# Attention with row-paired score matmuls: the last round of a block behind the V products, and another order ahead of the first block

**Trace summary.** The page is one execution under the profiler, slowest core; times in us unless marked ns, Lnnn a source line. Parts: engine busy times, 40 slices in busy tenths (PEclk is TensorE's granted clock), DMA queues, the critical chain, the costliest instruction groups (busy, mean ns, idle before and its releaser), DMA issues. The chain is left out here.

```text
span 1468.2 us, 24211 instructions
## 1 busy us (share of the span) xinstructions
PE 1167.9 (80%) x7868; PEld 548.9 (37%) x7869; DVE 973.7 (66%) x2051; ACT 724.9 (49%) x1439; POOL 323.7 (22%) x394
## 2 busy tenths in 40 slices
PE   4899989989989989989989966877445279992383
PEld 1233323323323323323323323547324157771262
DVE  4899778778778878878879904785534356660264
ACT  1277767767767767767767763111101123330122
POOL 5130300310310401301300002410244400017306
PEclk7699999999999999999999998995556689996596
DMA  5463071080080170270350005400000111121114
GB/s 118 80 127 66 1 156 36 1 175 18 9 167 18 51 138 5 68 124 1 87 91 1 16 1 165 168 0 1 17 34 26 45 50 54 54 61 57 43 43 143
DMA packets 81555, 92.41 MB, mean 63 GB/s; under 512 B 12856, under 2 KB 65464, under 8 KB 79800
## 3 DMA queue, kind: packets, MB, share of 16 engines
q1 hardware_dynamic: 76464, 82.43, 24.8%
q0 software_dynamic: 4096, 8.40, 1.8%
q10 hardware_dynamic: 904, 0.40, 0.2%
HBM read 59.66 MB, written 31.26 MB: 62 GB/s over the span
## 5 line engine op out<-in xcount | busy, mean ns | idle before, releaser
L764 DVE TENSOR_REDUCE neg_half<-slot 128x1 f32<-128x512 f32 x1024 | 635.2, 683 | 148.3 <-PE slot L515 127.7
L676 ACT ACTIVATE probs<-ring 128x512 f32<-128x512 f32 x1024 | 529.5, 603 | 185.7 <-PE ring L525 183.4
L525 PE MATMUL ring<-stack_q,stack_k 50*128 50x512 bf16 (+1 forms) x2048 | 419.1, 389 | 50.5 <-issue 36.5
L582 PE MATMUL acc<-probs,v_sb 128*32 128x512 f32 x2048 | 277.9, 615 | 0.0
L525 PEld LDWEIGHTS ring<-stack_q,stack_k 50*128 50x128 bf16 (+1 forms) x2048 | 150.0, 94 | 314.0 <-issue 162.9
L518 PE MATMUL slot<-twin_k,twin_q 48*128 48x512 bf16 x512 | 184.6, 397 | 12.2 <-DVE neg_half L764 11.9
L515 PE MATMUL slot<-stack_k,stack_q 48*128 48x512 bf16 x512 | 166.0, 401 | 12.7 <-DMA twin_q<-parts_dram 12.2
L1380 PE MATMUL ps_h<-w_sb,xt 128*128 x156 | 87.6, 645 | 58.0 <-ACT xt L1434 40.1
L432 POOL CAST m_parts<-neg_max 128x16 bf16<-128x16 f32 x32 | 6.3, 196 | 519.2 <-DVE neg_max L770 519.2
L1518 POOL DMA_INDIRECT z_all<-rows_out,pos_out x64 | 71.2, 1112 | 210.5 <-SPq L1348 136.5
L1434 ACT ACTIVATE xt<-ps_x 128x128 f32<-128x128 f32 x79 | 21.9, 277 | 163.4 <-PE ps_x L1371 88.8
(11 more groups left out here) (155 smaller groups left out, 1225.5 us busy)
## 6 DMA issues: line engine op xcount, KB each, us to landing
parts_dram<-parts SPq DMA_DIRECT2D x30, 384.0 KB, 5.3
stack_k<-parts_dram SPq DMA_DIRECT2D x16, 384.0 KB, 5.9
stack_q<-parts_dram SPq DMA_DIRECT2D x32, 192.0 KB, 7.6
rows_in<-zeros SPq DMA_DIRECT2D x1, 5056.0 KB, 20.2
x_in<-rows_in SPq DMA_DIRECT2D x79, 64.0 KB
rows_out<-y SPq DMA_DIRECT2D x78, 64.0 KB
xp<-in_x SPq DMA_DIRECT2D x8, 512.0 KB, 6.6
stack_k<-parts_dram SPq DMA_DIRECT2D x16, 256.0 KB, 3.9
```

The source lines that it names most:

```text
L525: return pe.matmul(out[:, :], stack_k[s % STACK_BUFS][rows, h, kt * P:(kt + 1) * P], stack_q[s % STACK_BUFS][rows, half, h, :], start=star ...
L582: mm = pe.matmul(acc[32 * h:32 * h + 32, :], v_sb[s // G % 2][:, kt, s % G * HG + h, :], probs[:, j % PROBS, h, :], start=(kt == 0), stop= ...
L676: act.activation(probs[:, j % PROBS, h, :], ring[n % S_BANKS][:, :], ACT.Exp).then_inc(s_empty[n % S_BANKS], 1)
L764: dve.tensor_reduce(neg_half[q % 2][:, half, k:k + 1], slot[n % M_BANKS][:, :], AX.X, ALU.max, negate=True).then_inc(m_empty[n % M_BANKS], 1)
```

**Old kernel.**

| what | value |
|---|---|
| median of 3 runs | 1466.8 us |
| profiled execution | 1469.98 us, span 1468.2 us |
| TensorE busy over the span | 1167.9 us (80%) |
| VectorE busy | 973.7 us (66%) |
| ScalarE busy | 724.9 us (49%) |
| 400 to 600 us: TensorE, VectorE, ScalarE busy | 185.85, 160.06, 141.51 us of 200 |
| 20 to 60 us: granted clock, as a share of full speed | 0.50 |
| 400 to 600 us: granted clock | 0.97 |
| exponential, 128x512, x1024 | mean of one 603 ns |
| reduction of a maximum, 128x512, x1024 | mean of one 683 ns |
| first reduction of a maximum starts | 27.63 us |

**Computes.**

```python
x = _L0_conv_ref(x, w_proj, b_proj, w_out, b_out)       # x: (8, 128, 32, 32), so N = 1024 tokens of 128
t = _to_tokens(x)
t = t + _L1_attn_ref(_ln_t(t), Wq, Wk, Wv)
t = t + _L1_ffn_ref(_ln_t(t), Wr, br, W1, b1, W2, b2)

def _L0_conv_ref(x, w_proj, b_proj, w_out, b_out):      # NUM_HEADS = 8, HEAD_DIM = 16
    tokens = x.reshape(B, C, N).transpose(0, 2, 1)
    qkv = (tokens @ w_proj + b_proj).reshape(B, N, NUM_HEADS, 3 * HEAD_DIM)
    q, k, v = jnp.split(qkv, 3, axis=-1)
    attn = jnp.einsum('bihd,bjhd->bijh', q, k) * SCALE
    attn = jax.nn.softmax(attn, axis=2)
    res = jnp.einsum('bijh,bjhd->bihd', attn, v).reshape(B, N, NUM_HEADS * HEAD_DIM)
    out = res @ w_out + b_out + tokens
    return out.transpose(0, 2, 1).reshape(B, C, H, W)
```

**Modification.** The six rounds of a block are now listed in ROUNDS. Five of them stay in the job "block"; the sixth (a maximum with B3) becomes a job "rest" that stands behind the V products of the block before and behind the side job. Blocks without maxima use the same list, and no longer take all four banks at their start. Fills are counted by rows and by kind of bank. The load of the residual is issued behind the stores of the next batch's parts and the row maxima. Ahead of the first block, the bias loads go to SyncE's queue, ScalarE writes the first part next to the projection, VectorE makes the others for all four blocks (GpSimd none), q's bias is scaled on VectorE, TensorE begins with 12 transposes, one solo pair of maxima fewer stands ahead of the first turn, and the first row maxima are stored ahead of the second unit's twin load.

```diff
+ROUNDS = ((0, 4), (1, 5), (2, 0), (3, 1), (4, 2), (5, 3))
...
-    nmax = 2 * UNITS * QB
     m = AHEAD_FIRST
     for t in range(STEPS * BLOCKS):
-        pair = m + 1 < nmax
-        put(10 * t, "block", (t // BLOCKS, t % BLOCKS, m if pair else None))
-        m += 2 * pair
-        if t % 2 and m < 2 * t + 2 + AHEAD_MAX and pair:
+        maxima = min(2, 2 * UNITS * QB - m)
+        put(10 * t, "block", (t // BLOCKS, t % BLOCKS, m, maxima))
+        put(10 * t + 6, "rest", (t // BLOCKS, t % BLOCKS, m, maxima))
+        put(10 * t + 12, "pv", (t // BLOCKS, t % BLOCKS))
+        m += maxima
+        if t % 2 and m < 2 * t + 2 + AHEAD_MAX and maxima:
             for n in range(2):
                 put(10 * t + 7, "solo", (m + n,))
             m += 2
-        put(10 * t + 12, "pv", (t // BLOCKS, t % BLOCKS))
     for s in range(STEPS):
         for at, kind, args in side_jobs(s):
-            at = 10 * (s * BLOCKS + at) + 4
+            t = s * BLOCKS + at
+            put(10 * t + 4, kind, args)
             if kind == "out":
-                outs(at, *args)
-                placed[-2:] = [(p[0] + 9 * (n + 1), *p[1:]) for n, p in enumerate(placed[-2:])]
-            else:
-                put(at, kind, args)
+                put(10 * t + 23, "stats", args)
+                put(10 * t + 42, "aggr", args)
...
-    first += [("solo", (n,)) for n in range(QB + 2)] + [("mturn", (0,))]
-    first += [("solo", (n,)) for n in range(QB + 2, AHEAD_FIRST)]
+    first += [("solo", (n,)) for n in range(QB + 1)] + [("mturn", (0,))]
+    first += [("solo", (n,)) for n in range(QB + 1, AHEAD_FIRST)]
     return first + [j[2:] for j in placed]
 
 
-def bank_uses(job):
+def halves(job):
 
     kind, args = job
-    if kind == "block":
-        s, j, m = args
-        maxima = [] if m is None else [("max", (m + n, half)) for half in (1, 0) for n in range(2)]
-        return [("score", (s, 4 * j + h)) for h in range(HG)] + maxima
     if kind == "solo":
-        return [("max", (args[0], half)) for half in (1, 0)]
-    return [job] if kind in S_KINDS + M_KINDS else []
+        return [(("max", (args[0], tile)), tile, 1) for tile in range(2)]
+    if kind not in ("block", "rest"):
+        return []
+    s, j, m, maxima = args
+    met, out = set(), []
+    for r, pair in enumerate(ROUNDS):
+        for tile, n in enumerate(pair):
+            use = ("score", (s, 4 * j + n)) if n < HG else ("max", (m + n - HG, tile))
+            if n < HG + maxima and (kind == "rest") == (r == len(ROUNDS) - 1):
+                out.append((use, tile, int(n >= HG or use in met)))
+            met.add(use)
+    return out
+def filled_by(job):
+    kind, args = job
+    return [job] if kind in S_KINDS + M_KINDS else [use for use, _, last in halves(job) if last]
+def begun_by(job):
+    kind, args = job
+    return [job] if kind in S_KINDS + M_KINDS else [use for use, _, last in halves(job) if use[0] == "max" or not last]
 
 
 ORDER = job_order()
-USES = [use for job in ORDER for use in bank_uses(job)]
+USES = [use for job in ORDER for use in begun_by(job)]
 S_USE = {use: n for n, use in enumerate(u for u in USES if u[0] in S_KINDS)}
 M_USE = {use: n for n, use in enumerate(u for u in USES if u[0] in M_KINDS)}
 
...
-    def first_split(eng, own, blocks):
-        for k, n in enumerate(blocks):
-            src, part = block_parts(n)
-            left = probs[:, n, 0, :]
-            wait_taken(eng, ("proj", (0, n)))
-            eng.tensor_copy(part[0], src[:, :]).then_inc(own, 1)
-            eng.wait_ge(own, 3 * k + 1)
-            eng.tensor_tensor(left, src[:, :], part[0], ALU.subtract).then_inc(own, 1)
-            eng.wait_ge(own, 3 * k + 2)
-            eng.tensor_copy(part[1], left).then_inc(own, 1)
-        eng.wait_ge(own, 3 * len(blocks))
-        for n in blocks:
-            src, part = block_parts(n)
-            eng.tensor_tensor(part[2], probs[:, n, 0, :], part[1], ALU.subtract).then_inc(s_split, 1)
...
+            b_parts = b_proj.rearrange("(g h t d) -> t g d h", g=G, h=HG, t=3)
             sp.dma_start(w_all[:, :], w_proj).then_inc(s_w, 16)
             sp.dma_start(xp[0][:, :], x[0]).then_inc(s_x[0], 16)
+            for s in (1, 0):
+                for g in range(G):
+                    sp.dma_start(b_qk[s][g * GROWS:(g + 1) * GROWS, :], b_parts[s, g].unsqueeze(2),
+                                 allow_slow_non_contiguous=True).then_inc(s_b[s], 16)
+            sp.dma_start(b_v[:, :], b_proj.rearrange("(h t d) -> t h d", t=3, d=DH)[2].unsqueeze(2),
+                         allow_slow_non_contiguous=True).then_inc(s_wo, 16)
...
             load_stack(1)
+            put_max_rows(0)
             load_twin(1)
-            put_max_rows(0)
             for b in range(B):
                 put_max_rows(4 * b + 1)
-                if b:
-                    wait_filled(sp, ("out", (b - 1, OUTS - 1)))
-                sp.dma_start(xr[:, :], x[b]).then_inc(s_xr, 16)
                 if b + 1 < B:
                     put_parts(b + 1)
                     load_stack(2 * b + 2)
                 put_max_rows(4 * b + 2)
+                if b:
+                    wait_filled(sp, ("out", (b - 1, OUTS - 1)))
+                sp.dma_start(xr[:, :], x[b]).then_inc(s_xr, 16)
...
-            def four_scores(s, j, m):
-                if j % KT == 0:
-                    half = j // KT
-                    if half == 0:
-                        pe.wait_ge(s_stack[s % STACK_BUFS], 16 * stack_dmas(s))
-                    pe.wait_ge(s_mrow[half], (s + 1) * (16 * MROWS))
-                bank, first = [], []
-                if m is not None:
-                    for n in range(2):
-                        unit_ready((m + n) // QB, (m + n) % QB)
-                    for h in range(HG):
-                        bank.append(free_bank(("score", (s, 4 * j + h))))
-                        first.append(first_half(bank[h], s, j, h, A))
-                        if h < 2:
-                            maximum(m + h, 1)
-                        else:
-                            second_half(bank[h - 2], s, j, h - 2, first[h - 2])
-                    for n in range(2):
-                        maximum(m + n, 0)
-                        second_half(bank[n + 2], s, j, n + 2, first[n + 2])
-                else:
-                    for h in range(HG):
-                        bank.append(free_bank(("score", (s, 4 * j + h))))
-                    for h in range(2):
-                        first.append(first_half(bank[h], s, j, h, A))
-                        first.append(first_half(bank[h + 2], s, j, h + 2, BB))
-                    for h in range(2):
-                        second_half(bank[h], s, j, h, first[2 * h])
-                        second_half(bank[h + 2], s, j, h + 2, first[2 * h + 1])
+            first = {}
+            def rounds(job):
+                if job[0] == "block":
+                    s, j = job[1][:2]
+                    if j % KT == 0:
+                        half = j // KT
+                        if half == 0:
+                            pe.wait_ge(s_stack[s % STACK_BUFS], 16 * stack_dmas(s))
+                        pe.wait_ge(s_mrow[half], (s + 1) * (16 * MROWS))
+                for use, tile, last in halves(job):
+                    kind, args = use
+                    if kind == "max":
+                        unit_ready(args[0] // QB, args[0] % QB)
+                        maximum(free_bank(use), *args).then_inc(m_fill[tile], 1)
+                    elif not last:
+                        score(free_bank(use), *args, (A, BB)[tile], True).then_inc(s_begun[tile], 1)
+                        begun[tile] += 1
+                        first[use] = s_begun[tile], begun[tile]
+                    else:
+                        pe.wait_ge(*first[use])
+                        out = ring[S_USE[use] % S_BANKS]
+                        score(out, *args, (A, BB)[tile], False).then_inc(s_fill[tile], 1)
...
+            pe.wait_ge(s_const, 1)
+            for n in range(12):
+                pe.transpose(acc[:, n % 4 * P:(n % 4 + 1) * P], ident[:, :], ident[:, :])
...
+            def exp(use):
+                s, i = use[1]
+                j, h, n = i // HG, i % HG, S_USE[use]
+                if h == 0 and s * BLOCKS + j >= PROBS:
+                    act.wait_ge(s_pv, s * BLOCKS + j - PROBS + 1)
+                if h == 0 and s == 0 and j < PROBS:
+                    act.wait_ge(s_split, 4)
+                wait_filled(act, use)
+                act.activation(probs[:, j % PROBS, h, :], ring[n % S_BANKS][:, :],
+                               ACT.Exp).then_inc(s_empty[n % S_BANKS], 1)
...
-                if kind == "block":
-                    s, j, _ = args
-                    exps(s, j)
-                    if j == COPY_AT[0]:
+                if kind in ("block", "rest"):
+                    for use in filled_by(job):
+                        if use[0] == "score":
+                            exp(use)
```

(135 more changed lines are left out.)

9 lines of the change are left out of this document (removed).

**Estimate beforehand.** TensorE was taken to set the pace in attention, up to 845 us. 1466.8 us, plus 75 for waits on head 3's bank, minus 6 for two small savings, gave 1536 us, range 1475 to 1565.

**Effect.** New time over old: 1.0027, so close to no change.

The changed kernel takes 1471.72 us (median of 42 runs, 1467.53 to 1477.75), the kernel before 1468.03 us beside it (42 runs). The ratio is 1.0027, with a 95% interval of 1.0017 to 1.0038: slower by a quarter of a per cent, and just under the range of 1475 to 1565 us that was forecast. The profiled execution has a span of 1469.1 us, against 1468.2 before.

The account below looks back on a forecast made before the run.

Parts of the forecast that it names:

- The residual's load: Load of the residual on SyncE's queue: claimed to wait on no path that TensorE shows, so nothing in the sum.
- The moved round: Last round put behind the V products: head 3's bank comes back late, at most 90 us over 243 blocks, 75 taken.
- a block with no side job: Attention block with nothing between: its fifth round was to start at 1.47 instead of 1.21 us, 0.26 us lost.
- a block behind a job that takes a bank of the ring: In 16 of 32 gaps, head 2 wants that bank already: a loss of about 0.48 us was claimed.
- The maximum's own gain: Hiding the last maximum's wait for VectorE's slot seems to save 0.13 us per block, but it comes back next block.
- The way to the other side: If head 3's bank comes free within 0.87 us, 0.13 us is hidden in 243 blocks: about 1432 us; faster, chance 0.14.
- the other two gains: Savings of 3 us in the blocks without maxima and 3 us ahead of the first block, 6 us in the sum.
- Blocks without maxima: The 13 attention blocks that wait for all four exponentials first: 3.13 us each should fall to some 2.9, saving 3 us.
- The first stretch: Start of the kernel, with casts moved off GpSimd and the first maximum turned earlier: an estimated saving of 3 us.
- within 0.5%: Outcome that the changed kernel's time stays within 0.5% of the time before: chance 0.06.

**Why the prediction was wrong.**

Forecast were 1536 us, 69 us more than before; measured were 1471.72 against 1468.03, 3.7 us more. The main cause of the measured outcome is that two parts of the change cancel. The last round behind the V products costs 60.5 us of attention, because head 3's bank of the ring comes back later than the next block wants it. The residual's load behind the parts saves 48.2 us, because six stalls of TensorE vanish. With the load alone moved, the kernel took 1423.82 us against 1474.52 for the kernel before on the same chip; with all of the change but the moved round, 1419.7 us; with all of the change but the moved load, 1520.04 us. The two sizes hold for taking the load first and the round second. In the other order they are smaller: with the load in its old place the rest of the change costs 47.0 us of attention, and moving the load then gives 37.0 back.

**The residual's load was taken to lie on no path, worth 0 us: this step failed, and it decides the outcome.** SyncE issues its DMAs in program order. The residual's load of a batch waits for the last output product of the batch before, and it stood ahead of the parts' store, the nine stack loads and the two 4 KB loads of the row maxima. Hardly anything waited for the residual itself (GpSimd, three times, 1.3 us in all). But in the batch looked at, the row maxima of the next step were issued 5.2 us after ScalarE had made them, behind the stack loads, and landed 6.6 to 7.2 us after that; block 0 of the step waited for them, 6.1 us without a matmul, and its period was 9.8 us instead of 2.52. Such a period of 8.9 to 9.8 us came in six steps of the 16. With the load moved, the rows were issued as soon as they were made and landed in 2.2 to 3.1 us (1.7 to 1.8 in the changed kernel). A stall and a slower block behind it cost about 8 us together, six times. The Trainium skill (DMA: Bandwidth & Descriptors, section Queues, rings and completion order) says that each DMA engine consumes the descriptors of a ring in order. By that rule a small load behind large ones waits for them, and the trace agrees, with 6.6 to 7.2 us against 1.7 to 3.1 for the same 4 KB. It does not show the rule alone: the first of the two loads landed at 210.77, 0.6 us ahead of the last stack load, and how much of the time was order and how much the busy DMA engines was not separated.

The prediction read the list of waits and found no wait of TensorE for a DMA. The stalls were in it under another name: seven waits for "issue", 34.2 us, the longest 6.1, and ScalarE's longest wait for TensorE of 7.2 us. In a loop whose period is 2.5 to 4 us no such wait is ordinary. Only steady blocks had been looked at one by one. The mean says the same: the 99 blocks with no side job had a median of 2.52 us and a mean of 3.02.

**The moved round was forecast to cost TensorE a wait for head 3's bank: right in its mechanism, too large in its size.** 75 us were forecast and 60.5 measured with the load already moved. For the kernel that the prediction had in mind, with the load worth nothing, the whole sum was +69 us; with the load left in its old place the change cost 47.0 us of attention, and 45.5 in the kernel's time. That head 3's score is what costs was shown by two kernels with an extra round: with only the score behind the V products the kernel took 1513.24 us; with only the maximum there, 1460.74; the waits for exponentials were 188 us in the one and 6 in the other.

- For a block with no side job 0.26 us were forecast and 0.12 measured. The bank was taken to come back after 1.26 us; it took 1.11: 0.45 from the matmul's start to the exponential's, 0.60 for it, 0.06 until the next matmul on the bank. The 0.51 of the forecast was read at head 0, and there it is 0.50 in the changed kernel too (534.23 to 534.73); the program has head 0's exponential wait for V products as well, head 3's only for its bank. The 0.15 was read in the stretch without maxima, where TensorE had been idle for 1.07 us.
- For a block behind a job that takes a bank of the ring 0.48 were forecast, and 0.35 (output product, turn of the maxima) to 0.49 (projection, V, transposes back) measured. There head 2 wants the bank, a round earlier. ScalarE also copies the job's result first, in 0.60 to 0.69 us for the last three and 0.38 and 0.26 for the others; that this makes the difference fits, but was not tested.
- Two matmuls start 0.21 us apart, but one round's result is seen only some 0.45 us after its start. The Trainium skill (TensorE: Matmul & The Clock Gate, section Single matmul latency) gives (398 + N)/2.4 ns at the high clock for a full array, an estimate of 379 ns at 512 columns; the trace has a mean of 384 on 48 and 50 rows.

**The maximum's own gain was forecast to be nil: right.** The block's last round went from 1.21 to 1.33 us after the first, not below 1.21. With only the maximum behind the V products, so that head 3's bank was out of the way, a plain block still took 2.71 us: 0.19 more than the 2.52 of before, for an extra round of 0.21. TensorE's weight loads waited as long for VectorE there as in the kernel before (62.8 us against 57.1, between 80 and 800 us).

**The way to the other side** was given as 1432 us if the bank came free in time. The terms stated do not give that: 0.13 us in each of 243 blocks off 1466.8 is 1435 us, and 1429 with the 6 us of the other two gains. It was not what happened, since the bank did not come free in time.

**Blocks without maxima: forecast from 3.13 to some 2.9 us, measured 2.61**, as they no longer wait for all four exponentials. From the V products of block 242 to those of the last, 40.9 us became 38.0: the 3 us that were forecast. Here too two things met: with the round back in its place the same stretch took 34.3 us, so the new list alone was worth 6.5, of which the moved round took 3.7 away.

**The first stretch: forecast 3 us.** VectorE's first reduction started at 24.1 us instead of 27.6 and the first V products at 56.9 instead of 61.7. But the granted clock between 60 and 80 us was 0.83 instead of 1.00, and the first 12 periods took 45.4 us instead of 39.6. With the round back in its place and the rest of the change in, the first V products started at 59.6 and the 12 periods took 42.2, so there the first stretch gave nothing that lasted (59.6 + 42.2 against 61.7 + 39.6).

**Behind the attention, which the change leaves alone,** the profiled run of the changed kernel took 565.4 us where that of before took 574.5 and those of the five experiments 574.6 to 578.5. Nearly all of it lies in one stretch that begins 158 us behind the attention, where the same 210 matmuls took 106 us before (1052 to 1158) and 98 after (1062 to 1160). In the traces of attention the change costs 10.0 us (-48.2 for the load, +60.5 for the round, -2.3 for the rest); these 9.1 us take most of that away again, and leave the span 0.9 us longer. Why that stage ran shorter there was not found. No experiment touched it, and it is one trace of each kernel, while the 42 times of the kernel before spread over 17 us.

In sum: forecast +75 - 3 - 3 + 0 = +69 us, measured +3.7. With the load's 48 us known, the same sum would have come to 1468 + 69 - 48 = 1489 us, 17 us above the 1471.72 measured. In the traces the round's size (14.5) and the stage behind the attention (9.1) lie below that sum, and the first stretch and the blocks without maxima brought less than the 6 us forecast (2.3 us, with everything else of the change), which is 3.7 the other way: 19.9 us. The two traces differ by 0.9 us where the medians differ by 3.7, and that brings the 19.9 to 17. So it is luck that the measured time came within 4 us of the range: a saving of 48 us was missing from the sum, a cost was too large in it, and a "within 0.5%" was given a chance of 0.06.

**What to carry to other kernels.**

Follow an in-order DMA queue from each wait to what stands behind it: a load that nobody needs early, but that waits long, can delay a 4 KB transfer that the next stage starts on. Compare mean and median of a loop's period before calling it steady, and look at every wait that is longer than a period, also one named "issue". When two effects meet in one loop, take each out alone: their sizes depended here on the order (48.2 and 60.5 us, or 47.0 and 37.0). Before a filling matmul is moved towards the next use of its bank, lay the way of the bank (matmul's start to reader, reader, back to the next matmul; 1.11 us here) beside the distance in rounds (four of 0.21 us), and count one round less for each side job that takes a bank from the same ring.

**What the runs showed of the hardware that was not expected.**

- Two loads of 4 KB landed in 1.7 to 1.8 us when the last stack load landed as they were issued, in 2.2 to 3.1 us when the last stack load landed 2.3 us after the first was issued, and in 6.6 to 7.2 us directly behind nine stack loads, with the DMA engines' share at 1.14 to 1.15.
- A stall of about 6 us cost more than itself: after it the granted clock was 0.50 from 212 to 215 us and 0.52 from 215 to 217, and the block behind took 3.5 to 4.0 us instead of 2.52. The Trainium skill (TensorE: Matmul & The Clock Gate, section What's actually happening) calls the throttled state the default, which activity lifts; the trace agrees, with 1.00 up to 206 us, TensorE idle from there to 212, and 0.50 from 212 to 215.
- The two matmuls of a round, on rows 0 to 49 and 64 to 111, started within 0.02 us of each other in the plain blocks shown, and rounds at full pace 0.21 to 0.22 us apart, while each matmul was recorded with 0.38 to 0.39 us.
